# Last attention of a four-layer kernel: five score banks in turn, maxima per head, evictions by two engines, contexts a group late

## The edit

Scores of head j of group g go to bank (4g + j) mod 5, maxima are taken one head at a time, and the next group's scores wait for three of the four exponentials. The transposes go through banks 5 and 6, in the fixed order `TURNS3`; ScalarE copies ten of the sixteen parts out, VectorE six, into two pairs of SBUF tiles that groups use in turn. The contexts of groups 0 to 2 are formed after the transposes of the next group have begun; all share bank 7 with the first three spreads. Queries are made in two banks; the keys of group 0 alone ahead of the first scores, those of groups 1 to 3 behind them, evicted by VectorE. A dummy Exp ahead of the first key eviction loads ScalarE's table. The first projections run between transposes. The number of matmuls, exponentials and copies is unchanged but for that dummy.

```diff
@@ -156,8 +156,8 @@
     p += mlp("m1", (2, 3, 0, 7), (4, 5), "s")
     p += norm("g", (6, 1)) + norm("h", (4, 5)) + norm("i", (2, 3))
     p += [(f"m2h{m}", "s", pin) for m, pin in enumerate((4, 5, 2, 3))] + [(f"m2o{e}", "s", e) for e in range(EC)]
-    p += [("q3", "v", 7), ("k3a", "s", 4), ("k3b", "s", 5), ("v3", "v", 6), ("own", "v", 7)]
-    p += [("lo", "v", 0), ("jT", "s", 5), ("m3h0", "s", 1), ("m3h1", "s", 2), ("m3o", "v", 3)]
+    p += [("k3a", "s", 6), ("q3a", "v", 7), ("q3b", "v", 4), ("k3b", "v", 5), ("k3c", "v", 7), ("v3", "v", 3), ("own", "v", 2)]
+    p += [("lo", "v", 2), ("jT", "s", 3), ("m3h0", "s", 4), ("m3h1", "s", 0), ("m3o", "v", 1)]
     return p
 
 
@@ -284,7 +284,7 @@
         q3 = cut(z_a, 4096, NG, P)
         v3 = cut(kv_zone, 2560, 2 * TC, NH, HP)
         sc3 = [cut(kv_zone, 4608 + 2048 * n, HPG, 2 * T) for n in range(2)]
-        pT3 = [cut(kv_zone, 8704 + 1024 * n, 2 * TC, HPG // 2, P) for n in range(2)]
+        pT3 = [[cut(zone, at + 1024 * n, 2 * TC, HPG // 2, P) for n in range(2)] for zone, at in ((kv_zone, 8704), (z_a, 4608))]
         ctx3 = cut(kv_zone, 10752, NG, P)
         ri3 = [cut(kv_zone, 11264 + 128 * n, P) for n in range(2)]
         wide3 = [cut(kv_zone, 11520 + 128 * n, HPG, HP) for n in range(2)]
@@ -1716,114 +1716,183 @@
             g.wait_ge(S("l2_s_full"), H2 + 2)
             g.memset(v3, 0.0).then_inc(S("v3_set"), 1)
 
+        TURNS3 = ("001", "000", "010", "011", "100", "101", "110", "111", "200", "201", "211", "210", "301", "300", "310", "311")
+        OUT_S = ("000", "001", "010", "100", "110", "111", "201", "210", "301", "310")
+        OUT_V = ("011", "101", "200", "211", "300", "311")
+        def turned_out(t):
+            if t in OUT_S:
+                return S("r_pt_s"), OUT_S.index(t) + 1
+            return S("r_pt_v"), OUT_V.index(t) + 1
+        def turn_bank(t):
+            return ps[:, 5 + int(t[2]), :]
+        def turn_dst(t):
+            g, p, kh = (int(c) for c in t)
+            return pT3[g % 2][p][:, 2 * kh:2 * kh + 2].rearrange("p c j t -> p (c j t)")
+        def turn_ready(eng, t):
+            eng.wait_ge(S("r_tr_full"), TURNS3.index(t) + 1)
+            if int(t[0]) >= 2:
+                eng.wait_ge(S("r_o_full"), int(t[0]) - 1)
+        def spread_bank(g):
+            return ps[:, 7, P:2 * P] if g + 1 < NG else ps[:, 1, 0:P]
+        def score_bank(g, j):
+            return (HPG * g + j) % 5
         def pe_layer3(pe):
-            queries, keys = turns.open(pe, "q3"), [turns.open(pe, "k3a"), turns.open(pe, "k3b")]
-            def query_part(k):
+            keys = {n: turns.open(pe, n) for n in ("k3a",)}
+            queries = [turns.open(pe, "q3a"), turns.open(pe, "q3b")]
+            def query_part(k, half):
 
                 pe.wait_ge(S("own_t"), k + 1)
-                for g in range(NG):
-                    m = pe.matmul(queries[:, g * P:(g + 1) * P], qw_pad[:, k, g * P:(g + 1) * P], ownT[:, k, :],
-                                  start=(k == 0 and g == 0), stop=(k == EC - 1), skip_group_check=True)
+                for g in range(2 * half, 2 * half + 2):
+                    m = pe.matmul(queries[half][:, (g % 2) * P:(g % 2 + 1) * P], qw_pad[:, k, g * P:(g + 1) * P], ownT[:, k, :],
+                                  start=(k == 0 and g % 2 == 0), stop=(k == EC - 1), skip_group_check=True)
                 return m
 
-            def key_part3(k, g):
-                return pe.matmul(keys[g // 2][:, (g % 2) * T:(g % 2 + 1) * T], kw_pad[:, k, g * P:(g + 1) * P], xT[:, k, :],
-                                 start=(k == 0 and g % 2 == 0), stop=(k == EC - 1), skip_group_check=True)
+            def key_part(bank, at, k, g):
+                return pe.matmul(bank[:, at * T:(at + 1) * T], kw_pad[:, k, g * P:(g + 1) * P], xT[:, k, :], start=(k == 0),
+                                 stop=(k == EC - 1))
 
             def scores(g):
-                if g + 1 < NG:
-                    pe.wait_ge(S("r_q"), g + 1)
+                if g % 2:
+                    pe.wait_ge(*turns.emptied("q3a" if g == 1 else "q3b"))
                 else:
-                    pe.wait_ge(*turns.emptied("q3"))
-                if g % 2:
-                    pe.wait_ge(*turns.emptied("k3a" if g == 1 else "k3b"))
+                    pe.wait_ge(S("r_q"), 1 + g // 2)
+                if g == 2:
+                    pe.wait_ge(S("r_k"), 2)
                 else:
-                    pe.wait_ge(S("r_k"), 2 + g // 2)
+                    pe.wait_ge(*turns.emptied({0: "k3a", 1: "k3b", 3: "k3c"}[g]))
+                if g >= 2:
+                    pe.wait_ge(*turns.emptied("v3" if g == 2 else "own"))
                 if g:
-                    pe.wait_ge(S("r_p"), HPG * g)
+                    pe.wait_ge(S("r_p"), HPG * g - 1)
                 for j in range(HPG):
                     r = slice(HP * j, HP * (j + 1))
-                    m = pe.matmul(ps[:, j, :], q3[r, g, :], k3[r, g, :], start=True, stop=True)
+                    m = pe.matmul(ps[:, score_bank(g, j), :], q3[r, g, :], k3[r, g, :], start=True, stop=True)
                 m.then_inc(S("r_s_full"), 1)
 
-            def transposes(g, p, kh):
-                n = 4 * g + 2 * p + kh
+            def transposes(t):
+                g, p, kh = (int(c) for c in t)
                 pe.wait_ge(S("r_p"), HPG * g + HALF * (p + 1))
-                if n > 1:
-                    pe.wait_ge(S("r_pt"), n - 1)
+                last = [u for u in TURNS3[:TURNS3.index(t)] if u[2] == t[2]]
+                if last:
+                    pe.wait_ge(*turned_out(last[-1]))
                 for kc in range(2):
                     for j in range(HALF):
-                        m = pe.transpose(ps[:, 4 + kh, (HALF * kc + j) * P:(HALF * kc + j + 1) * P],
+                        m = pe.transpose(turn_bank(t)[:, (HALF * kc + j) * P:(HALF * kc + j + 1) * P],
                                          sc3[g % 2][:, HALF * p + j, (2 * kh + kc) * P:(2 * kh + kc + 1) * P], ident[:, :])
                 m.then_inc(S("r_tr_full"), 1)
 
-            def context(g):
-                pe.wait_ge(S("r_pt"), 4 * g + 4)
+            def context(g, halves=(0, 1)):
+                for kh in halves:
+                    for p in range(2):
+                        pe.wait_ge(*turned_out(f"{g}{p}{kh}"))
                 if g:
                     pe.wait_ge(S("r_c"), g)
-                for kc in range(4):
-                    for j in range(HPG):
-                        m = pe.matmul(ps[HP * j:HP * (j + 1), 6, 0:P], v3[:, kc, HPG * g + j, :], pT3[j // HALF][:, kc, j % HALF, :],
-                                      start=(kc == 0), stop=(kc == 3))
-                m.then_inc(S("r_o_full"), 1)
+                for kh in halves:
+                    for kc in range(2 * kh, 2 * kh + 2):
+                        for j in range(HPG):
+                            m = pe.matmul(ps[HP * j:HP * (j + 1), 7, 0:P], v3[:, kc, HPG * g + j, :], pT3[g % 2][j // HALF][:, kc, j % HALF, :],
+                                          start=(kc == 0), stop=(kc == 3))
+                if halves[-1] == 1:
+                    m.then_inc(S("r_o_full"), 1)
 
...
                 pe.wait_ge(S("r_wide"), g + 1)
-                if g:
-                    pe.wait_ge(S("r_ri"), g)
-                pe.matmul(ps[:, 7, 0:P], wide3[g % 2].rearrange("p j d -> p (j d)"), ident[:, :], start=True, stop=True)\
+                if g + 1 < NG and g:
+                    pe.wait_ge(S("r_c"), g)
+                pe.matmul(spread_bank(g), wide3[g % 2].rearrange("p j d -> p (j d)"), ident[:, :], start=True, stop=True)\
                   .then_inc(S("r_e_full"), 1)
 
-            query_part(0)
+            def joined(k):
+                pe.wait_ge(S("r_c"), k + 1)
+                return pe.matmul(bank[:, 0:E], ctx3[:, k, :], ow_pad[:, k, :], start=False, stop=(k == NG - 1))
+            query_part(0, 0)
+            query_part(0, 1)
             pe.wait_ge(*turns.emptied("m2o0"))
-            for g in range(NG):
-                key_part3(0, g)
-            turns.close(query_part(1))
+            key_part(keys["k3a"], 0, 0, 0)
             pe.wait_ge(*turns.emptied("m2o1"))
-            key_part3(1, 0)
-            turns.close(key_part3(1, 1))
-            key_part3(1, 2)
-            turns.close(key_part3(1, 3))
+            turns.close(key_part(keys["k3a"], 0, 1, 0))
+            turns.close(query_part(1, 0))
+            turns.close(query_part(1, 1))
             scores(0)
+            bank = turns.open(pe, "k3b")
+            for k in range(EC):
+                m = key_part(bank, 0, k, 1)
+            turns.close(m)
+            bank = turns.open(pe, "k3c")
+            pe.wait_ge(*turns.emptied("q3a"))
+            for g in (2, 3):
+                for k in range(EC):
+                    m = key_part(bank, g - 2, k, g)
+            turns.close(m)
+            transposes("001")
+            pe.wait_ge(*turns.emptied("k3b"))
+            transposes("000")
```

(192 more changed lines are left out.)

## The computation

```python
def L3(x, context, key_mask):            # B=4, T=256, E=256, NH=16, HD=16
    latents = 128 rows of x for this core
    q = latents @ q_w + q_b
    k, v = split(concat([context, x]) @ kv_w + kv_b)       # 512 keys
    s = q @ k.T / HD  (masked)                             # per head 128 x 512
    p = softmax(s)
    y = latents + (p @ v) @ out_w + out_b
    h = rmsnorm(y) * postnorm_w
    return latents + gelu(h @ mlp_w1 + mlp_b1) @ mlp_w2 + mlp_b2
```

## Where the time went without the edit

| | us |
|---|---|
| median of 3 runs (lowest to highest) | 422.77 (422.36 to 422.95) |
| the profiled execution's own time | 422.58 |
| its span on the slowest core | 420.6 |
| spans of the eight cores | 419.1 to 420.6 |
| PE busy over the span | 381.7 (91%) |
| VectorE busy / ScalarE busy | 196.7 (47%) / 202.2 (48%) |
| L1861, 16 exponentials (ScalarE, 128x512), mean | 0.696 |
| L1914, 8 maxima of two heads (VectorE, 128x1024), mean | 1.220 |
| granted TensorE clock of the slowest core | 0.992 |

### One profiled run, no edit

How to read it: one execution, slowest core, us unless ns; L and a number is a source line. 1 busy time by engine, 2 the same in 40 slices (tenths; PEclk the granted TensorE clock), 3 DMA queues, 4 the chain that set the end, 5 groups by cost and what they waited for, 6 DMA issues and landing times.

```text
span 420.6 us, 6851 instructions; the slowest of 8 cores (419.1 to 420.6 us)
## 1 busy us (share of the span) xinstructions
PE 381.7 (91%) x2484; PEld 317.6 (76%) x2484; DVE 196.7 (47%) x513; ACT 202.2 (48%) x494; POOL 149.9 (36%) x186
## 2 busy tenths in 40 slices
PE   2897999998899888998999999989999998997797
PEld 2575888977678676687878989767798987885476
DVE  3339944438731497312144665533455554026510
ACT  2230425428773287814155556524565651418743
POOL 3430113635224452212145757443476744000000
PEclk9999899999899999999999999999999999999999
DMA  7995513271011020039098000018000000000000
GB/s 176 310 334 184 153 51 124 67 211 51 29 49 51 19 83 2 1 123 327 2 307 293 0 2 1 2 57 268 0 3 0 2 0 2 0 2 0 2 2 12
DMA packets 9524, 34.72 MB, mean 83 GB/s; under 512 B 1074, under 2 KB 2452, under 8 KB 7444
## 3 DMA queue, kind: packets, MB, share of 16 engines
q1 hardware_dynamic: 9492, 34.29, 25.7%
HBM read 34.16 MB, written 0.13 MB: 82 GB/s over the span
## 4 chain that ended last, share of the span: by engine, by line
PE 73%; issue 10%; DVE 7%; POOL 5%; ACT 3%; DMA 1%; SPq 0%; DVEq 0%; POOLq 0%; ACTq 0%
PE ps L389 10%; PE ps L1415 7%; PE ps L1395 6%; PE ps L1424 6%; PE ps L1377 4%; PE ps L624 4%; PE ps L366 3%; PE ps L1406 3%; PE ps L609 2%; PE ps L710 2%; POOL w_lo L591 2%; PE ps L1383 2%; PE ps L458 2%; PE ps L1630 2%; ACT kv_zone L1861 2%
## 5 line engine op out<-in xcount | busy, mean ns | idle before, releaser
L1591 POOL TENSOR_TENSOR z_a<-z_a,z_w 128x512 f32<-128x512 f32 x32 | 33.1, 1039 | 50.2 <-DVE z_w L1527 49.1
L591 POOL TENSOR_TENSOR w_lo<-z_s,w_hi 128x512 fp32r<-128x512 f32 x24 | 30.7, 1282 | 49.6 <-DVE z_a L871 26.4
L1465 ACT ACTIVATE z_a<-ps,z_w 128x257 f32<-128x257 f32 x64 | 29.8, 472 | 20.4 <-DVE z_w L1519 20.4
L1415 PE MATMUL ps<-z_a,kv_zone 128*128 128x256 f32 x128 | 34.6, 392 | 1.8 <-DVE w_lo L1539 1.6
L1474 ACT ACTIVATE z_a<-ps 128x512 f32<-128x512 f32 x32 | 19.1, 597 | 34.5 <-PE ps L1406 34.5
L1395 PE MATMUL ps<-kv_zone,z_w 128*128 128x257 f32 x128 | 33.2, 382 | 0.2
L1537 DVE TENSOR_SCALAR w_hi<-ps,cols 128x256 fp32r<-128x256 f32 x32 | 15.5, 484 | 35.1 <-PE ps L1424 34.5
L1415 PEld LDWEIGHTS ps<-z_a,kv_zone 128*128 128x128 f32 x128 | 21.8, 189 | 10.4 <-ACT z_a L1474 8.7
L1119 ACT ACTIVATE z_a<-z_a 128x256 f32<-128x256 f32 x64 | 28.3, 503 | 0.0
L1519 DVE TENSOR_REDUCE z_w<-ps 128x2 f32<-128x514 f32 x32 | 22.2, 694 | 12.0 <-PE ps L1395 12.0
L1424 PE MATMUL ps<-w_hi 128*128 128x256 f32 x64 | 23.9, 373 | 2.3 <-DVE w_lo L1539 2.3
(11 more groups left out here) (252 smaller groups left out, 935.4 us busy)
## 6 DMA issues: line engine op xcount, KB each, us to landing
z_s<-wkv_dram SPq DMA_DIRECT2D x32, 256.0 KB, 3.4
z_a<-w_dram SPq DMA_DIRECT2D x2, 1024.0 KB, 12.1
z_w<-w_dram SPq DMA_DIRECT2D x2, 1024.0 KB, 7.3
z_s<-wq_dram SPq DMA_DIRECT2D x1, 2048.0 KB, 9.4
z_a<-wo_dram SPq DMA_DIRECT2D x1, 2048.0 KB, 11.4
z_a<-wq_dram SPq DMA_DIRECT2D x1, 2048.0 KB, 9.8
z_w<-wo_dram SPq DMA_DIRECT2D x1, 2048.0 KB, 16.6
z_a<-fc_dram SPq DMA_DIRECT2D x2, 1024.0 KB, 19.9
```

The lines of the kernel that those rows point to most:

```text
L591: g.tensor_tensor(w_lo[:, c], src, w_hi[:, c].bitcast(F32), ALU.subtract).then_inc(S("kv_lo"), 1)
L1415: m = pe.matmul(ps[:, 6, 0:T], vh[a][:, kc, h * D2:(h + 1) * D2], prT[h % 2][:, kc, :], start=(kc == 0), stop=(kc == 1))
L1465: m = s.activation(pr[h % 2][:, q, :], ps[:, 2 * (h % 2) + q, 0:KEYS], ACT.Exp, bias=small["neg"][h % 2][:, q:q + 1], accum_out=small["sum ...
L1591: g.tensor_tensor(part, part, wide(small["inv"][h % 2], 2, [P, TC, T]), ALU.mult).then_inc(S("l2_norm"), 1)
```

## Timing with the edit

Change in run time: -1.5%.

| | before | after |
|---|---|---|
| median, us (lowest to highest of those compared) | 422.77 (422.36 to 422.95) | 416.22 (415.87 to 417.80) |
| ratio after to before | | 0.9854, 95% interval 0.9822 to 0.9886 |
| profiled execution: span of the slowest core, us | 420.6 | 414.2 |
| attention stretch, first query matmul to first filler matmul, us | 34.14 | 27.78 |
| TensorE busy in that stretch, us | 27.95 | 27.68 |

One execution of the kernel before, of 472.76 us, was slow and is left out of the comparison. The medians differ by 6.55 us; the ratio goes by the means, which differ by 6.2 us. Between the profiled executions the span shrank by 6.4 us, and the stretch of the last attention alone accounts for 6.36 us of that. That stretch is the best ruler of this study: it took 34.12 to 34.16 us on all eight cores before and 27.78 to 27.79 us on all eight after.

A forecast was written before the change was run, and what follows sets the result against it. The prediction took TensorE to become the limit of the last attention, with nearly no gaps: 422.8 - 6.2 (idle time) - 0.3 (hidden gaps) + 0.6 (new waits) = 416.9 us, range 415.5 to 418.9 us.

The forecast's parts named there:

- from there to the end, which was forecast to stay: Tail of the kernel, from the filler matmuls on: its time stays as it was.
- TensorE's idle time, summed over five stretches of the profile, is the gain: Last attention, 379 to 407 us: TensorE idle 1.02 + 1.41 + 1.41 + 1.41 + 0.95 = 6.2 us, all gone at best.
- First scores some 2.5 us sooner: Start of the last attention: three quarters of the key matmuls move behind the first scores, which start about 2.5 us sooner.
- Scores no longer wait for the last exponential: Last attention: five score banks in turn let the next group's scores run before the last exponential; no separate size.
- Contexts a group late don't wait for a fresh copy: Last attention: contexts formed a group late no longer wait for a fresh eviction; no separate size.
- ScalarE carries the ring in the middle: Middle of the last attention: ScalarE, busy 4.79 of 6 us with exponentials and all sixteen evictions, keeps TensorE waiting.
- About 0.6 us of new waits: Last attention: the fixed orders add about 0.6 us of new waits, chiefly for VectorE.
- less 0.3 us for ends hidden in gaps: Last attention: recorded matmul ends hide a little of each gap, so 0.3 us more is gained.
- VectorE grows to about 19 us in some 24, below TensorE: Last attention: VectorE's 13.5 us grow by 3.7 us of evictions, three key evictions and overhead; TensorE becomes the limit.
- The feared case: Last attention: VectorE's in-order queue blocks ScalarE and TensorE, 1.6 us in each of four groups, eating the gain; 423.2 us.

## Review

### Why the prediction was right

The prediction was 416.9 us, in a range from 415.5 to 418.9 us; the kernel took 416.22 us. The main cause: TensorE stood idle for 6.2 us in the 34.14 us between the first query matmul and the filler matmuls of the last attention, and after the change it is idle for 0.1 us in 27.78 us. Hardly anything else moved: from there to the end, which was forecast to stay, it is 13.24 us before and 13.28 us after, and the stretch begins 0.08 us sooner.

- **TensorE's idle time, summed over five stretches of the profile, is the gain (forecast 6.2 us).** Right: the stretch became 6.36 us shorter. That the gaps were real and TensorE the limit afterwards was shown with the same six extra matmuls put ahead of three contexts: they cost nothing in the kernel before (34.14 us, idle down to 3.59 us) and 2.80 us in the changed one.
- **First scores some 2.5 us sooner, with three quarters of the key matmuls in former idle time.** Right: counted from the first query matmul on TensorE's timeline they start after 2.81 us where it was 5.34 us. With those keys put ahead of the scores again in the changed kernel, the stretch was 2.26 us longer.
- **Scores no longer wait for the last exponential.** Right in kind; no size was forecast. The trace of the kernel before has only one such wait, of 0.34 us, yet the changed kernel with four score banks in place of five took 2.87 us longer in the stretch: once the other waits are gone, this one is what TensorE meets.
- **Contexts a group late don't wait for a fresh copy.** Right in kind, and the largest wait of the kernel before, 4.2 of 6.20 us. Put back into their own group in the changed kernel, with VectorE's order fitted, the contexts made the stretch 5.12 us longer, where 2.5 to 3.8 us had been expected. Each such wait delays the next scores, these the maxima, the exponentials and the copies behind them, so behind a copy of 0.6 us TensorE waited 1.5 us. Yet late contexts alone in the kernel before made its stretch 1.20 us longer, since its scores and transposes went on waiting for exponentials.
- **ScalarE carries the ring in the middle (ring: scores, maxima, exponentials, transposes, copies, contexts, each handed from one engine to the next).** In part. 5.2 of TensorE's 6.20 us of waits before ended on ScalarE (4.2 on copies, 1.0 on exponentials). But its load was not what counted most: with all sixteen copies put back on it, in the new order, the stretch was only 1.09 us longer. What the sharing of the copies brings alone in the old order stayed untried.
- **About 0.6 us of new waits, less 0.3 us for ends hidden in gaps.** The first term was too high: TensorE is idle for 0.1 us in the stretch, on every core. The second was right: TensorE's recorded busy time for the same 284 matmul records is 0.27 us less, 27.68 against 27.95 us. With 0.1 and 0.27 us the sum is 422.8 - 6.2 - 0.27 + 0.1 = 416.4 us; the missing 0.5 us of waits is most of the 0.7 us by which the forecast was too high.
- **VectorE grows to about 19 us in some 24, below TensorE.** Right: 18.4 us busy in the 22 us from 377 to 399 us, 5.73 of 6 us at its fullest. The feared case, VectorE's queue holding up the others by 1.6 us in each of four groups, did not come: no TensorE wait on VectorE is left. (Its time was given as 423.2 us; 416.9 us and 4 x 1.6 us make 423.3 us.)

Undoing one part at a time in the changed kernel (copies, keys, banks, contexts) costs 1.09 + 2.26 + 2.87 + 5.12 = 11.3 us in all, nearly twice the gain of 6.36 us. The parts depend on each other, so no share of the gain belongs to one part, and what maxima of two heads in one instruction would have cost in the new order wasn't tried.

The Trainium skill, page "PSUM — Partial Sum Buffer", section "Summary: rules for kernel authors", says that a matmul running while PSUM is read should target another bank than the one being read. The kernels here keep to this with four banks too, by waiting for the last exponential; the fifth bank saves that wait, 2.87 us in the changed order.

### What to carry to other kernels

Where an engine that does irreducible work stands waiting in a ring of engines, sum its idle time in that stretch: it is about what a new order can give (6.20 us idle, 6.36 us gained here), and filler work put into the gaps shows at little cost whether they are real. Here the ring was cut at several places at once: a spare buffer at the handover in, consumers one turn late at the handover out, and independent work in the first gap. The one part tried alone in the old order, the late consumers, made it 1.20 us slower. A short wait in the old trace does not say that its cure is worth little: the scores' wait of 0.34 us was worth 2.87 us once the rest was mended. The order inside every engine's queue is part of the schedule: with the contexts back in their own group the stretch was 6.94 us longer with VectorE's queue as it stood and 5.12 us longer with it refitted.

### What the runs showed of the hardware

After long waits TensorE's granted clock fell on some cores and not on others. With the keys of all groups made ahead of the first scores, two cores had the same single wait of 2.29 us; one kept its clock, the other did not (columns as in the rows by stretch, the granted clock third from the end):

```profile
core 1: us, PE busy (x) PEld busy (x) DVE busy (x) ACT busy (x) POOL busy (x), PEclk, DMA share, GB/s
...
376.00:382.00 6.00, 3.71 (x26) 2.24 (x28) 3.60 (x7) 2.81 (x9) 0.00 (x0) 1.00 0.00 0
382.00:388.00 6.00, 5.89 (x43) 3.83 (x35) 4.71 (x11) 5.04 (x13) 0.29 (x1) 1.00 0.00 0
```

```profile
core 0: us, PE busy (x) PEld busy (x) DVE busy (x) ACT busy (x) POOL busy (x), PEclk, DMA share, GB/s
...
376.00:382.00 6.00, 3.71 (x21) 2.37 (x20) 2.99 (x6) 2.06 (x6) 0.00 (x0) 0.97 0.00 0
382.00:388.00 6.00, 6.00 (x32) 3.91 (x31) 3.35 (x9) 4.07 (x11) 0.29 (x1) 0.75 0.00 0
```

On core 0 the granted clock averaged 0.75 in the stretch after the one with 3.71 of 6 us busy, so it spent part of it at the lower level, 1.2 GHz, and the attention took 31.66 us there against 30.04 us on core 1. The kernel before, whose longest wait is 1.41 us, and the changed one showed 1.00 on all eight cores in this stretch, though in an earlier session than the runs told here. That the wait brought the clock down is not shown: with six extra matmuls in the changed kernel core 6 was at 0.88 from 376 to 382 us while TensorE was busy 6.00 of 6 us. The Trainium skill, page "TensorE: Matmul & The Clock Gate", section "A second HAM failure mode: psum-queue depth-cycling", tells of a kernel whose short idle times between groups of matmuls made the clock swing; core 0 is in line with that, core 1 is not. What sets the two cores apart stayed open.

A copy of 128x512 fp32 from PSUM took 0.595 us on ScalarE and 0.688 us on VectorE. The Trainium skill, page "VectorE: DVE Perf Modes", section "Specifications", states that ScalarE sits closer to PSUM and VectorE closer to SBUF; the two times agree in direction, and no run here shows that this is the reason. On VectorE a maximum over 128x512 from PSUM took 0.684 us and one over two banks (128x1024) 1.220 us.
